# Routing an expert layer in groups of two tiles instead of four, spread over two tiles, beside a recurrent chain

### Which function is being tuned?

```
def _derivative(q, p, drive, coupling, bias):
    dq = q - q ** 3 / 3.0 - p + drive + jnp.tanh(q) @ coupling.T + bias
    dp = EPSILON * (q + ALPHA - BETA * p)
...
scores = jax.nn.sigmoid(xf @ gate_w.T)
_, topk_idx = jax.lax.top_k(scores + gate_bias, TOPK)
w = jnp.take_along_axis(scores, topk_idx, axis=-1)
w = w / jnp.sum(w, axis=-1, keepdims=True) * ROUTE_SCALE
for e in range(N_EXPERTS):
    we = jnp.sum(jnp.where(topk_idx == e, w, 0.0), axis=-1)
    g_e, u_e = jnp.split(xf @ up_w[e].T, 2, axis=-1)
    out = out + (silu(g_e) * u_e) @ down_w[e].T * we[:, None]
return x + shared + out
```

### Which lines change?

A group has two tiles now, so there are 16 groups. The instructions of a group are spread over the two tiles that follow it: 0 to 24 in the first of them, an even tile (`ROUTE_FIRST`), and 25 to 43 in the second, an odd one (`ROUTE_SECOND`), nearly everywhere one at a place. TensorE counts ranks at stage 7 of the even tile and makes the list row at stage 6 of the odd one, and `list_out` comes at the start of the tile behind. GpSimd sends the group's first tile at stage 2 and its second at stage 4 of the odd tile. The last group is routed in tile 32, as before (`ROUTE_LAST`). `io`, `idx` and the semaphores of the sends are kept twice, by odd and even groups, and what routing has in PSUM moves from the bank of the scores to a bank of its own (`ps_n`). By the table of jobs tile 8 is the first with expert jobs, 50 jobs lie in tiles 8 to 32, and the tail has 22.

```diff
-GROUPS = (4,) * 8
+GROUPS = (2,) * 16
 def listed_groups(n):
-    return sum(first < n for first in FIRST_OF[1:])
+    return sum(first < n - 1 for first in FIRST_OF[1:])
-ROUTE_AT = [((), (), (), (), ()),
-            ((0, 1), (2,), (3, 4), (5, 6), (7,)),
-            ((8, 9), (10, 11), (12, 13, 14), (15, 16), (17, 18)),
-            ((19, 20), (21,), (22, 23, 24), (), ()),
-            ((), (), (25, 26, 27), (28, 29), (30, 31)),
-            ((32,), (33,), (34, 35, 36), (37,), ()),
-            ((38,), (39,), (40,), (41,), ()),
-            ((42,), (43,), (), (), ())]
-SENT_AT = {4: (), 5: (0,), 6: (1, 2), 7: (3,)}
+ROUTE_FIRST = [((), (), (), (), ()),
+               ((0,), (1,), (2,), (3,), (4,)),
+               ((5,), (6,), (7,), (8,), (9,)),
+               ((10,), (11,), (12,), (13,), ()),
+               ((), (14,), (15,), (16,), (17,)),
+               ((18,), (19,), (20,), (21,), ()),
+               ((22,), (23,), (24,), (), ()),
+               ((), (), (), (), ())]
+ROUTE_SECOND = [((), (), (), (25,), (26,)),
+                ((27,), (28,), (29,), (30,), (31,)),
+                ((32,), (33,), (34,), (35,), (36,)),
+                ((37,), (38,), (39,), (40,), ()),
+                ((), (41,), (42,), (43,), ()),
+                ((), (), (), (), ()),
...
+def route_of(tile):
+    if tile == TILES:
+        return len(GROUPS) - 1, ROUTE_LAST
+    if tile in FIRST_OF[1:]:
+        return group_of(tile - 1), ROUTE_FIRST
+    if tile - 1 in FIRST_OF[1:]:
+        return group_of(tile - 2), ROUTE_SECOND
+    return None
...
-        io = sb("io", [P, GM, IOW])
+        io = sb("io", [P, 2, GM, IOW])
-        idx = sb("idx", [P, 2 * GM], I32)
+        idx = sb("idx", [P, 2, 2, GM], I32)
...
-                    if routed and 4 <= i:
-                        for j in SENT_AT[i]:
-                            if j < GROUPS[group_of(pos.tile - 1)]:
-                                send_rows(pos, j)
+                    if chain and pos.tile - 1 in FIRST_OF[1:] and i in (2, 4):
+                        send_rows(group_of(pos.tile - 2), i // 2 - 1)
+                    if not chain and i in (5, 6):
+                        send_rows(len(GROUPS) - 1, i - 5)
...
-                if pos.tile - 1 in FIRST_OF[1:]:
+                if pos.tile - 2 in FIRST_OF[1:]:
                     list_out(listed_groups(pos.tile))
...
-                    if routed and i == 3:
+                    if last and i == 3:
                         ranks(group_of(pos.tile - 1))
...
-                    if routed and i == 7:
+                    if chain and i == 6 and pos.tile - 1 in FIRST_OF[1:]:
+                        list_row(group_of(pos.tile - 2) + 1)
+                    if chain and i == 7 and pos.tile in FIRST_OF[1:]:
+                        ranks(group_of(pos.tile - 1))
+                    if last and i == 7:
                         list_row(group_of(pos.tile - 1) + 1)
```

More of the change, by code:

```diff
@@ L219, in build, with all_sent @@
                      x_t[1][:].rearrange("p a c -> p (a c)").bitcast(F32)]
+        def all_sent(eng, groups):
+            for odd in range(2):
+                tiles = sum(GROUPS[odd:groups:2])
+                if tiles:
+                    eng.wait_ge(s[f"sent1{odd}"], 16 * tiles)
+                    eng.wait_ge(s[f"sent2{odd}"], 16 * tiles)
         def p_ready(eng, pos, i):
@@ L519, in add_result, with tile_part @@
                     in_=y[:], in_offset=None, compute_op=ALU.add).then_inc(s["y_free"], 16)
-            def tile_part(pos, chain, weights, routed, before):
+            def tile_part(pos, chain, weights, before):
                 for i in range(GS):
@@ L686, in drive_of, with base_of @@
                     ALU.mult, ALU.add).then_inc(s["d_rdy"], 1)
[L688 removed]
+            def base_of(pos, i, ffn):
                 k, st = i % STAGES, i // STAGES
@@ L699, in base_of @@
                     end_of_tile(pos)
-                if routed:
-                    routing(group_of(pos.tile - 1), ROUTE_AT[i][0])
+                if route_of(pos.tile):
+                    g_route, table = route_of(pos.tile)
+                    routing(g_route, table[i][0])
                 if k < 2:
@@ L710, in base_of @@
                     ALU.add).then_inc(s["half_base"], 1)
-                if routed:
-                    routing(group_of(pos.tile - 1), ROUTE_AT[i][1])
+                if route_of(pos.tile):
+                    routing(g_route, table[i][1])
                 p_ready(dve, pos, i)
@@ L909, in shared_out, with tile_part @@
                 stt(res[:], ps_y[:], 1.0 / (SW * SH), res[:], ALU.mult, ALU.add).then_inc(s["res_rdy"], 1)
-            def tile_part(pos, chain, weights, ffn, experts, routed, before, more):
-                g = group_of(pos.tile - 1)
+            def tile_part(pos, chain, weights, ffn, experts, before, more):
+                g, table = route_of(pos.tile) or (0, ROUTE_LAST)
+                routed = route_of(pos.tile) is not None
                 for i in range(GS):
                     if chain:
-                        base_of(pos, i, ffn, routed)
+                        base_of(pos, i, ffn)
                     else:
@@ L918, in tile_part @@
                             end_of_tile(pos)
-                        for at in ROUTE_AT[i][:2]:
+                        for at in table[i][:2]:
                             routing(g, at)
@@ L926, in tile_part @@
                     if routed:
-                        routing(g, ROUTE_AT[i][2])
+                        routing(g, table[i][2])
                     if weights:
@@ L935, in tile_part @@
                     if routed:
-                        routing(g, ROUTE_AT[i][3])
+                        routing(g, table[i][3])
                     if chain:
@@ L955, in tile_part @@
                     if routed:
-                        routing(g, ROUTE_AT[i][4])
+                        routing(g, table[i][4])
                     if not chain and i == 5:
@@ L1075, in experts_of, with tile_part @@
                 return dict(zip(range(x0, x1), found))
-            def tile_part(pos, chain, ffn, experts, routed, before, last=False):
+            def tile_part(pos, chain, ffn, experts, before, last=False):
                 for i in range(GS):
```

87 lines of the change are left out of this document (46 added, 41 removed).

### Where does the old version spend its time?

How to read it: one execution, slowest core, us unless ns; L and a number is a source line. 1 busy time by engine, 2 the same in 40 slices (tenths; PEclk the granted TensorE clock), 3 DMA queues, 4 the chain that set the end, 5 groups by cost and what they waited for, 6 DMA issues and landing times.

```text
span 1453.6 us, 45451 instructions
## 1 busy us (share of the span) xinstructions
PE 1244.1 (86%) x17668; PEld 896.9 (62%) x17668; DVE 1035.7 (71%) x2636; ACT 642.9 (44%) x1660; POOL 826.4 (57%) x1008
## 2 busy tenths in 40 slices
PE   3666765777799989998999899989998999889886
PEld 3544544555577757775777677766776677545553
DVE  6778777778877888788877878897779777511111
ACT  5656554444345534443445344544544444212221
POOL 6657557555656566665666566656665766342222
PEclk9778886999799999999999999999999999989998
DMA  4433444111234333333334343334333433555553
GB/s 147 118 105 113 117 118 127 42 31 31 78 60 67 65 90 67 64 68 88 72 64 62 95 79 60 60 77 90 69 63 64 104 60 57 127 124 83 78 84 55
DMA packets 179553, 117.15 MB, mean 81 GB/s; under 512 B 136912, under 2 KB 146512, under 8 KB 179344
## 3 DMA queue, kind: packets, MB, share of 16 engines
q1 hardware_dynamic: 163216, 76.16, 24.7%
q0 software_dynamic: 16128, 38.09, 13.4%
HBM read 39.95 MB, written 47.00 MB: 60 GB/s over the span
## 4 chain that ended last, share of the span: by engine, by line
PE 51%; DVE 15%; DMA 10%; issue 10%; POOL 8%; ACT 5%; SPq 1%; POOLq 0%; DVEq 0%; ACTq 0%
PE ps_g L1023 11%; PE ps_u L1023 11%; PE ps_y L1037 10%; DMA result<-y,tok 6%; PE ps_rk L999 6%; PE ps_rk L1004 6%; PE ps_rk L1000 5%; POOL expert_rows L499 3%; PE ps_t L1030 2%; POOL vel L471 2%; DVE tanh L709 1%; DVE th L759 1%; DVE q L734 1%; DMA x_t<-expert_rows 1%; DVE tanh L697 1%
## 5 line engine op out<-in xcount | busy, mean ns | idle before, releaser
L999 PE MATMUL ps_rk<-th,cw 128*128 128x64 f16 x4096 | 291.8, 198 | 127.2 <-ACT th L565 116.3
L999 PEld LDWEIGHTS ps_rk<-th,cw 128*128 128x128 f16 x4096 | 273.0, 101 | 144.5 <-ACT th L565 123.1
L1037 PE MATMUL ps_y<-w,ht 128*128 (+3 forms) x1224 | 293.2, 385 | 2.5 <-DVE ht L904 2.2
L1000 PE MATMUL ps_rk<-th,cw 128*128 128x64 f16 x4096 | 291.8, 198 | 0.0
L1023 PE MATMUL ps_g<-w,x_t 128*128 x864 | 261.3, 315 | 25.7 <-DMA x_t<-expert_rows 25.0
L1000 PEld LDWEIGHTS ps_rk<-th,cw 128*128 128x128 f16 x4096 | 266.6, 101 | 6.8
L563 ACT ACTIVATE tanh<-q 128x256 f32<-128x256 f32 x257 | 99.3, 387 | 381.5 <-DVE q L734 257.9
L471 POOL TENSOR_TENSOR vel<-q,p 128x256 f32<-128x256 f32 x256 | 227.8, 890 | 69.0 <-DVE q L734 55.2
L1023 PE MATMUL ps_u<-w,x_t 128*128 x864 | 261.0, 315 | 0.0
L482 POOL TENSOR_TENSOR p<-p,vel 128x256 f32<-128x256 f32 x192 | 142.8, 744 | 195.6 <-DVE base L715 111.3
L1023 PE MATMUL ps_g<-w,qp 128*128 128x352 f16 x768 | 237.6, 322 | 0.0
(11 more groups left out here) (141 smaller groups left out, 2112.5 us busy)
## 6 DMA issues: line engine op xcount, KB each, us to landing
result<-res SPq DMA_DIRECT2D x33, 256.0 KB, 3.5
drv<-in_drive SPq DMA_DIRECT2D x64, 128.0 KB, 2.1
res<-in_rows SPq DMA_DIRECT2D x32, 256.0 KB, 3.2
x_t<-in_up SPq DMA_DIRECT2D x30, 256.0 KB, 2.7
y<-in_up SPq DMA_DIRECT2D x20, 256.0 KB, 3.0
x_t<-in_down SPq DMA_DIRECT2D x10, 256.0 KB, 2.7
y<-in_down SPq DMA_DIRECT2D x10, 256.0 KB, 2.9
x_t<-in_down SPq DMA_DIRECT2D x10, 192.0 KB
```

The lines of the kernel that those rows point to most:

```text
L999: mm(ps_rk[:, o], lo, th[:, 0, k], start=o == k == 0, stop=False)
L1000: mm(ps_rk[:, o], hi, th[:, 0, k], start=False, stop=False)
L1037: last = mm(ps_y[:], ht[0:hn, a, k], weights(hn, b, UP + k * N, N), start=first and k == 0 and a == b, stop=final and k == len(HK) - 1 and ...
```

### How long did it take before?

| | |
|---|---|
| three executions | 1451.04, 1454.1, 1455.99 us; median 1454.1 us |
| the profiled execution | 1455.38 us, of which the span from the first to the last instruction is 1453.6 us |
| busy: TensorE | 1244.1 us (86% of the span) |
| busy: VectorE | 1035.7 us (71%), 2636 instructions |
| busy: GpSimd | 826.4 us (57%) |
| busy: ScalarE | 642.9 us (44%) |
| mean granted clock of TensorE | 0.946 of full speed |
| last chain of waits, share of the span | TensorE 51%, VectorE 15%, DMA 10%, GpSimd 8% |

### What was expected?

TensorE bounds unrouted expert tiles; routing lost 51.4 us in tiles 8 to 31. Terms -13.3, -4.0, -5.8, +7.0 and +1.0 sum to -15.1 from 1455.4, giving 1440 us; likeliest case 1425 to 1449, range 1420 to 1460.

### Did it help?

Run time went down by 1.5%.

The changed kernel takes 1429.8 us (median of four runs, 1425.0 to 1439.1) against 1452.6 us for the kernel before on the same chip: a ratio of 0.985, with a 95% interval of 0.981 to 0.989. On another chip it was 1434.1 (six runs, 1424.9 to 1441.0) against 1452.4, 0.986 [0.983, 0.989]. It is faster, by 18 to 23 us. The profiled execution took 1427.3 us (span 1425.6).

A forecast was written before the change was run, and what follows sets the result against it.

The forecast's parts named there:

- Two adds at the end, and the last tile's sends: End of program: 23 adds in the last row, not 25, -13.3 us; four last-group sends in place of eight, -4.0.
- Even tile, 1.4: Tiles 8 to 31, first tile of a pair: routing costs 1.4 us (0.4 to 3.0), 1.1 of it in stages 2 and 3.
- Odd tile, 2.4: Tiles 8 to 31, second tile: 2.4 us (2.1 to 5.6), 1.9 from stage 2 sends, 0.5 from the list row.
- Tiles 5 to 7, +7.0: Tiles without experts, now given three routing halves: 2.4, 2.2 and 2.4 us, together +7.0 (+4 to +11.3).
- Tiles 0 to 4, +1.0: Weight-loading tiles: one set, 10.0 us in tile 4, becomes three halves at 11, so +1.0 (-2.5 to +5).
- halving the groups halves nothing: Slower rival, VectorE in stages 2 and 3: instructions cost the same at half width, 7.2 us a pair, 1489 us; chance 0.18.
- All hidden: Rival: every routing instruction finds a gap; list, ranks and a shorter stall stay, 2.3 us a pair, 1416 us; chance 0.13.
- Even: Rival: the odd tile pays for sends in stage 4 as well, 1.1 us more a pair, 1453 us; chance 0.12.

The follow-up runs named there:

- e3: Changed kernel with experts held back from tile 8 to tile 9, leaving two more adds behind the last tile: 1448.3 us, 0.997 of the kernel before.
- e10: Changed kernel with the sends at the ends of stages 4 and 7 of odd tiles instead of 2 and 4: 1406.9 us, 0.970 of the kernel before.
- e8: Kernel before with its first group's four sends moved from stages 5 to 7 of tile 4 into stages 0 to 2 of tile 5: 1455.2 us, 0.999.
- e6: Changed kernel with routing pieces re-placed where they looked covered, several in stages 1 and 5, sends left at stages 2 and 4: 1441.6 us, 0.990.
- e7: Changed kernel with routing pieces re-placed as in e6 and the sends at stages 1 and 4 of odd tiles: 1428.7 us, 0.980 of the kernel before.
- e5: Kernel before with groups of two and nothing else, a whole set of routing in every second tile: 1461.3 us, 1.007 of the kernel before.
- e11: Changed kernel with the sends at the ends of stages 1 and 7 of odd tiles instead of 2 and 4: 1407.2 us, 0.968 of the kernel before.
- the repeat: Changed kernel run again without edit on another chip: 1434.1 us, 0.986 of the kernel before; six runs from 1424.9 to 1441.0, profile of 1441.0 us.
- e9: Changed kernel with both of a group's tiles sent at the end of stage 2 of the odd tile, none in stage 4: 1493.1 us, 1.026.
- e2: Changed kernel with the first send of odd tiles moved from the end of stage 2 to stage 1: 1406.8 us, 0.970 of the kernel before.
- e12: The same edit as e2, sends at stages 1 and 4 of odd tiles, measured again on another chip: 1407.7 us, 0.970 of the kernel before.

### Why was the prediction right, and where it missed?

Faster was right and the time, 1429.8, lies 10 us below the forecast. By its steps:

- *Two adds at the end, and the last tile's sends.* Right in mechanism and size (-14.9 and -3.8 for -13.3 and -4.0); e3 put the two adds back and lost 13.5 us in the last row.
- *Even tile, 1.4.* Measured 1.13 in tile 26: stages 2 and 3 1.15 (1.1 forecast), stages 4 and 5 -0.35 (0.1), 6 and 7 0.32 against the earlier trace rows's remainder of 8.98. The held instruction that was named, L842, is there with 0.70 us, and L847 beside it with 0.77. One row behind this step was read loosely: L817 of the kernel before, 1.60 us from 1106.07, did not start while L482 ran, which had ended at 1105.02; it began 0.15 us ahead of GpSimd's L471 (1106.22, 1.29 us) and ended 0.16 us after it.
- *Odd tile, 2.4.* Measured 2.27 in tile 27, with the wait of 2.34 us at VectorE's hidden tile that was forecast as 1.9. The wait cost what was forecast: stage 3 lost 1.90. One part of this step was wrong: the routing of stages 2 and 3 was taken as covered by the wait. In stage 3 it was; stage 2 lies ahead of the wait and lost 0.50, with a routing instruction, L900 of the new code, held for 0.69 us beside GpSimd's L515. And e10 shows that without any send ahead the tile still loses 1.0 (35.94 for 34.92), as instructions are held in stage 3 then: moving the sends away saves 1.25 of 2.27, not 1.90. The sends of stage 4 cost nothing, as taken; stages 4 and 5 of the odd tile took 7.97 against 8.33. The list row's 0.5 is there, 9.43 against 8.98 in stages 6 and 7. The upper bound of this step, 5.6, is 0.6 more than its terms give (2.5, 2 and 0.5).
- *Tiles 5 to 7, +7.0.* Measured 6.0.
- *Tiles 0 to 4, +1.0: the term that was mis-sized.* It took 11 us for three halves, priced from the 10.0 us of tile 4. Measured, tile 2 is 0.7 below its own time without routing, tile 3 4.3 above (50.08 for 45.80), and tile 4 9.4 below; tiles 0 and 1, where neither kernel routes, are 1.5 below, which is scatter, and luck here (e8, the kernel before up to tile 4, took 95.5 us for the two, the kernel before 97.2, the changed one 95.7): -7.4 in all. A weight tile has room for single pieces: with the same pieces in lumps tile 2 took 50.2 and 51.0 (e6, e7), not 46.8, and with a set for two unspread tile 4 took 54.3 (e5). Of what tile 3 pays, its sends make about half: stage 3 took 7.82 us and 6.71 with no send ahead of it (e10), stage 5 6.14 and 5.03 without (e11). The rest of it stays open.
- *What no step held: the clock.* The forecast had no price for TensorE's clock. In tiles 8 to 31 the profiled execution lost nothing to it and the repeat's 13.4 us, and the six runs of the repeat lie between such ends. With the same sends, the profiles of e3 and e6 lost it in one odd tile of 12 and in none. e9, with a longer wait, lost the clock in every odd tile, and e2, e10, e11 and e12, without the wait, kept 1.00 over tiles 8 to 31.

Of the rivals, "halving the groups halves nothing" was the dangerous one. Unspread, it nearly held: 6.3 us a pair in e5, over the 5.1 from which it decides. The rule it leaned on stands in the Trainium skill, Perfetto Trace Analysis, section Optimizing Scalar/DVE Operations: a fixed overhead for each VectorE instruction, and larger operations can help where the engine is saturated. e5 agrees, with VectorE busy for 38.09 of 41.28 us in the routed tile. In the changed kernel VectorE is busy for 32.32 of 36.05 and 30.43 of 37.19 us, and there the smaller operations, 303 more of them in tiles 8 to 31, cost less than the large ones had: 43.2 us for 51.4. "All hidden" failed on stages 2 and 3. "Even", which charged the sends of stage 4, failed by 7.97 us in stages 4 and 5.

Three things stay open. Whether the clock falls, at the same wait, in one tile and not in another is not settled: TensorE was as busy in stage 3 of the repeat as in the first profile (6.36 and 6.38 of 7.06 us), and idled as long behind it. The 1.1 us that every tile still loses to held instructions in stages 2 and 3 wasn't removed; the other places (e6, e7) took 0.3 of it off the even tiles and lost more elsewhere. And groups of four, spread in the same way, weren't tried.

### What carries over to other kernels?

Price a moved DMA issue by what is queued behind it on its engine and who waits for that: the same two instructions cost next to nothing at the end of stage 1 or 4; at the end of stage 2 they made VectorE wait 2.3 us, and four of them 4.9. Here small work for a busy engine was cheap in ones, spread thinly between dependent instructions, and dear in a lump; halving it saved a quarter of a set's price, while there were twice as many sets. When a stall stands ahead of the bound engine, look at its granted clock in the stage after, in more than one profile: in e9 the longer wait cost tile 27 another 2.5 us by itself and 2.7 by the clock.

### What was not expected of the hardware?

In one execution of the changed kernel TensorE was granted 0.62 to 0.72 of its clock in stage 4 of nine odd tiles and 1.00 in the three others, after the same wait; six runs on that chip took 1424.9 to 1441.0 us. With the sends moved out of the way, five runs lay within 4 to 8 us of each other (e2, e10, e11, e12). A VectorE instruction of 128x8 took 0.77 us beside a GpSimd operation and 0.16 without one, so what it costs here is set by where it meets the other engine more than by its size.
